# A shorter head for a fused stencil and feed-forward kernel: fewer stencil products on TensorE, one W1 block by an accumulating load, and neighbour sums moved to VectorE

### Which function is being tuned?

```python
du_dt = zX * lap_x + zY * lap_y + zR * y * (1.0 - y)      # y = x, reflect padding, per batch
even, odd = lt[:, ::2, :], lt[:, 1::2, :]                 # lt: tokens 1..16 of the stencil's output
m1 = (even[:, :4, :, None] * odd[:, :4, None, :]).reshape(Bx, Hx, Dx)
m2 = (even[:, 4:, :, None] * odd[:, 4:, None, :]).reshape(Bx, Dx, Hx)
h = einsum('bsd,hd->bsh', x, W1) + scale * einsum('bsd,bhd->bsh', x, m1) + b1
h = gelu(h, approximate=False)
out = einsum('bsh,oh->bso', h, W2) + scale * einsum('bsh,boh->bso', h, m2) + b2
x = x + out
```

### What does the change do?

- Tile 0 gets its centre term from ScalarE and VectorE (`scaled`, `mul`) instead of a fifth product; the diagonal for it is gone.
- Tile 2 is made by VectorE alone (`sums0`, `fin`, `tile`) instead of by two products. GpSimd adds the neighbours of tile 3.
- The layer-1 products of the first pair go by tiles of 128 tokens (`pair0`), as do the splits of the first half (`part0_h`, `part0_l`).
- The second W1 block is no longer loaded and then folded by VectorE: ScalarE writes the outer product (`outer(0, 1)`) and GpSimd issues a load that adds the weights to it.
- ScalarE's `nW` and `outer(0, 4)`, VectorE's `fold(0, 3)` and `w2l(0, 15)` and others change places; `fold(0, 15)` now stands ahead of `part_l(0, 6)`, and `ghL(0, 0, 7)` ahead of `scaled(1, 2)`.
- The neighbour sums of batch 1's tiles go from GpSimd to VectorE.
- In batches 1 to 7 `sum3` comes after `c22(b, 4)` and no longer ahead of the `w1lQ` before it; `scaled` of later batches waits for it.

```diff
 GpSimd
-            for i in range(2, NI):
+            sums3()
+            for i in range(1, NI):
                 add_W1(0, i)
             add_b2(0, 0)
-            for n in range(7):
-                side(1, n)
-                token(1, n)
             add_W1(1, 0)
-            side(1, 7)
-            token(1, 7)
...
+                if (b, i) == (0, 1):
+                    e.dma_start(flat(UVs[:, 2:4, :]), w1[1], accum_op=ALU.add).then_inc(d_raw1, 16)
+                    return
 TensorE
-                for d, k, src in ((1, 1, left), (1, 1, right), (0, 2, up), (0, 2, down), (3, 3, mid)):
-                    e.wait_ge(s_dg, k)
+                for d, src in ((1, left), (1, right), (0, up), (0, down)):
+                    e.wait_ge(s_dg, 2 - d)
...
+            def pair0(n):
+                e.wait_ge(s_tile, n + 1)
+                full(ph[2], 1, A11, n, True)
+                mm = full(ph[2], 3, A12, n, False)
...
+                full(ph[0], 0, A11, n, True)
+                mm = full(ph[0], 2, A12, n, False)
...
-            for n in (1, 2):
-                tokens0(n)
-                channels0(n).then_inc(s_sten, 1)
+            sums1().then_inc(s_sten, 1)
             even_row(1)
+            e.wait_ge(s_fold1, 1)
+            pair0(0)
             even_row(2)
-            e.wait_ge(s_fold1, 1)
-            e.wait_ge(s_tile, 2)
...
+            for n in range(1, 4):
+                pair0(n)
+
+            e.wait_ge(s_yht, 4)
             e.wait_ge(s_w1hB, 1)
 ScalarE
-            square(0)
+            e.wait_ge(s_zc, 4)
+            scaled(0, 0)
             scaled(0, 1)
             diagonals(0)
             scaled(0, 2)
+            diagonals(1)
+            outer(0, 1)
             scaled(0, 3)
-            diagonals(1)
             diagonals(2)
-            e.wait_ge(d_N, 16)
-            e.activation(nW, nM[:, 128:384], ACT.Identity, bias=zc[:, 1, 8:9], scale=zc[:, 0, 8:9]).then_inc(s_nw, 1)
             outer(0, 2)
+            outer(0, 3)
+            part0_h(0)
+            part0_h(1)
             e.wait_ge(s_row, 3)
             e.activation(EB2[:, :, :].rearrange("p a q -> p (a q)"), po[3][:, :], ACT.Copy).then_inc(s_rows2, 1)
-            outer(0, 3)
-            part_h(0, 0)
-            part_h(0, 1)
+            part0_h(2)
+            part0_h(3)
             w1h_plain(1)
...
             w2h(0, 15)
+            ghL(0, 0, 7)
             scaled(1, 2)
-            ghL(0, 0, 7)
 VectorE
-            tokens0(1)
-            channels0(1)
-            tokens0(2)
-            channels0(2)
+            sums1()
+            mul(0, 0)
+            sums0(2)
             tile0(0)
+            fold0()
             mul(0, 1)
-            sums0(3)
             tile0(1)
-            fold_W1(0)
             mul(0, 2)
-            tile0(2)
+            fin(0, 2)
+            tile(0, 2)
             mul(0, 3)
             fin(0, 3)
             tile(0, 3)
-            fold_W1(1)
-            part_l(0, 0)
-            part_l(0, 1)
+            part0_l(0)
+            part0_l(1)
             w1l_plain(1)
+            part0_l(2)
+            part0_l(3)
...
                 if i == 5:
                     part_l(0, 5)
+                    sums(1, 0)
                     mul(1, 0)
                     fin(1, 0)
-                elif i == 6:
-                    part_l(0, 6)
-                    scalars(1)
-                    tile(1, 0)
-                    mul(1, 1)
-                    fin(1, 1)
                 fold(0, 2 * i + 3, 0, 4)
 
+            part_l(0, 6)
+            scalars(1)
+            tile(1, 0)
+            sums(1, 1)
+            mul(1, 1)
             w2l(0, 15)
+            fin(1, 1)
             tile(1, 1)
             glL(0, 0, 7)
+            sums(1, 2)
...
                     c21(b, i - 1)
-                    if i == 4 and nxt:
-                        sum3(b + 1)
                     if i < 7:
                         w1lQ(b, i + 1)
...
                     c22(b, i)
+                    if i == 4 and nxt:
+                        sum3(b + 1)
```

More of the change, by code:

```diff
@@ L28, in adaln_ffn_kernel @@
             x0 = early.enter_context(nc.sbuf_tensor("x0", [128, 8, 1024], f32))
-            DG = early.enter_context(nc.sbuf_tensor("DG", [128, 4, 128], f32))
+            DG = early.enter_context(nc.sbuf_tensor("DG", [128, 3, 128], f32))
             wz = early.enter_context(nc.sbuf_tensor("wz", [128, 256], mybir.dt.bfloat16))
@@ L87, in adaln_ffn_kernel @@
         s_S1, s_S2, s_S3, s_S4 = sems("s_S1 s_S2 s_S3 s_S4")
-        s_sd, s_st = sems("s_sd1 s_sd2"), sems("s_st1 s_st2")
+        s_sd1, s_st1, s_yht, s_ylt = sems("s_sd1 s_st1 s_yht s_ylt")
         s_yh = sems(" ".join(f"s_yh{s}" for s in range(7)))
@@ L91, in adaln_ffn_kernel @@
         d_pk, d_N, d_ep, d_xs = sems("d_pk d_N d_ep d_xs")
-        d_raw, d_keep, d_back = sems("d_raw0 d_raw1"), sems("d_keep0 d_keep1"), sems("d_back0 d_back1")
-        s_rows2, d_f1, d_f2 = sems("s_rows2 d_f1 d_f2")
+        d_keep, d_back = sems("d_keep0 d_keep1"), sems("d_back0 d_back1")
+        s_rows2, d_f1, d_f2, d_raw0, d_raw1 = sems("s_rows2 d_f1 d_f2 d_raw0 d_raw1")
         d_e1, d_e2, d_td, d_us, d_vs, d_xr, d_xa = sems("d_e1 d_e2 d_td d_us d_vs d_xr d_xa")
@@ L107, in summed @@
         def summed(b, i):
-            return 8 * b + i - 1
+            return 8 * b + i
         def quads(b, i):
@@ L113, in parts @@
         def parts(b, s):
-            return b + 1 if s in (0, 1, 5, 6) else b
+            return b + 1 if s > 4 else b
         def steps(b, h, i):
@@ L152, in at_sum @@
         def at_sum(b, n):
-            return 8 * b + n - 2
+            return 8 * b + n - 1
         def at_mul(b, n):
-            return 8 * b + n
+            return 8 * b + n + 1
         def at_fin(b, n):
-            return 8 * b + n - 2
+            return 8 * b + n - 1
         def at_tile(b, n):
@@ L188, in adaln_ffn_kernel, with first4 @@
         parts_of = (A11, A12, S1, A11, A12, A21, A22)
+        def first4(y_, n):
+            return y_[:, 0:2, :, 128 * n:128 * n + 128].rearrange("p s c q -> p (s c) q")
         def yh_at(s):
@@ L347, in _ @@
             load_x0(3)
-            for i in range(2):
-                e.dma_start(UVs[:, 2 * i:2 * i + 2, :].rearrange("p h q -> p (h q)"), w1[i]).then_inc(d_raw[i], 16)
+            e.dma_start(flat(UVs[:, 0:2, :]), w1[0]).then_inc(d_raw0, 16)
             load_W2(0, 0)
@@ L499, in diagonal, with sums3 @@
                                        ALU.is_equal, 0.0, base=0, channel_multiplier=1)
[L501 to L508, removed]
+            def sums3():
+                mid, up, down, left, right = x_at(0, 3)
+                st, sd = sums_at(0, 3)
+                e.wait_ge(d_x[3], 16)
+                e.wait_ge(s_mt, 1)
                 e.tensor_tensor(sd, up, down, ALU.add).then_inc(s_md, 1)
-            def token(b, n):
-                mid, up, down, left, right = x_at(b, n)
-                st, sd = sums_at(b, n)
                 e.tensor_tensor(st, left, right, ALU.add).then_inc(s_mt, 1)
@@ L550, in _ @@
             diagonal(0, zt[:, 0, 0:1]).then_inc(s_dg, 1)
-            e.wait_ge(s_zc, 4)
-            diagonal(3, zc[:, 1, 0:1]).then_inc(s_dg, 1)
-            for i in range(2, NI):
+            sums3()
+            for i in range(1, NI):
                 add_W1(0, i)
             add_b2(0, 0)
-            for n in range(7):
-                side(1, n)
-                token(1, n)
             add_W1(1, 0)
-            side(1, 7)
-            token(1, 7)
             add_W1(1, 1)
@@ L587, in raw0, with sums1 @@
                 e.wait_ge(d_x[0], 16)
-                for d, k, src in ((1, 1, left), (1, 1, right), (0, 2, up), (0, 2, down), (3, 3, mid)):
-                    e.wait_ge(s_dg, k)
-                    mm = e.matmul(four(po[0][:, :]), DG[:, d, :], src, start=src is left, stop=src is mid)
-                return mm
[L593 to L599, removed]
+                for d, src in ((1, left), (1, right), (0, up), (0, down)):
+                    e.wait_ge(s_dg, 2 - d)
+                    mm = e.matmul(four(po[0][:, :]), DG[:, d, :], src, start=src is left, stop=src is down)
+                return mm
+            def sums1():
+                st, sd = sums_at(0, 1)
+                e.wait_ge(s_st1, 1)
+                e.matmul(four(po[1][:, :]), DG[:, 1, :], st, start=True, stop=False)
+                e.wait_ge(s_sd1, 1)
+                return e.matmul(four(po[1][:, :]), DG[:, 0, :], sd, start=False, stop=True)
             def even_row(j):
@@ L603, in even_row, with full @@
                     e.wait_ge(s_de, 4 * j + c + 1)
-                    mm = e.matmul((ph[1], ph[3], po[3])[j][:, 128 * c:128 * c + 128], ON[:, :], DE[:, j, c, :], start=True, stop=True)
+                    bank = (ph[1] if c < 2 else po[2], ph[3], po[3])[j]
+                    mm = e.matmul(bank[:, 128 * c:128 * c + 128], ON[:, :], DE[:, j, c, :], start=True, stop=True)
                 mm.then_inc(s_row, 1)
```

(88 more changed lines are left out.)

### Where does the old version spend its time?

The page is one execution under the profiler, slowest core; times in us unless marked ns, Lnnn a source line. Parts: engine busy times, 40 slices in busy tenths (PEclk is TensorE's granted clock), DMA queues, the critical chain, the costliest instruction groups (busy, mean ns, idle before and its releaser), DMA issues.

```text
span 1339.4 us, 17071 instructions
## 1 busy us (share of the span) xinstructions
PE 1333.8 (100%) x5878; PEld 1100.8 (82%) x5878; DVE 1036.4 (77%) x1761; ACT 794.2 (59%) x1370; POOL 273.3 (20%) x272
## 2 busy tenths in 40 slices
PE   9999999999999999999999999999999999999998
PEld 7887888888888888888888888888888888888887
DVE  8887799957898588976899768996689967665343
ACT  6654557645776457755577546675467754666432
POOL 1013222301333012320123201331022310232000
PEclk9999999999999999999999999999999999999999
DMA  7764288777777677775778767686767867676661
GB/s 243 189 160 150 53 213 215 205 202 196 191 205 207 204 209 192 198 209 180 209 194 222 188 203 208 190 216 177 228 180 203 214 183 204 161 191 164 172 196 48
DMA packets 140070, 253.52 MB, mean 189 GB/s; under 512 B 13648, under 2 KB 37456, under 8 KB 139984
## 3 DMA queue, kind: packets, MB, share of 16 engines
q1 hardware_dynamic: 122032, 201.43, 46.9%
q0 software_dynamic: 17376, 49.29, 21.9%
q10 hardware_dynamic: 576, 1.72, 0.3%
HBM read 189.34 MB, written 63.05 MB: 188 GB/s over the span
## 4 chain that ended last, share of the span: by engine, by line
PE 98%; DVE 1%; DMA 1%; POOL 0%; ACT 0%; issue 0%; POOLq 0%; DVEq 0%; SPq 0%
PE po L634 17%; PE po L636 17%; PE po L635 17%; PE ph L618 15%; PE ph L620 15%; PE ph L622 15%; PE ph L610 1%; DMA W2s<-in_w_dram 0%; PE ph L628 0%; PE po L590 0%; PE ph L661 0%; DVE W2l L1297 0%; DMA X<-in_xT_dram 0%; PE po L703 0%; DVE xr L1353 0%; PE ph L604 0%
## 5 line engine op out<-in xcount | busy, mean ns | idle before, releaser
L634 PE MATMUL po<-W2h,gh 128*128 128x512 f32 x1020 | 396.9, 389 | 0.8 <-DVE gl L1346 0.8
L636 PE MATMUL po<-W2h,gl 128*128 128x512 f32 x1020 | 396.8, 389 | 0.0
L635 PE MATMUL po<-W2l,gh 128*128 128x512 f32 x1020 | 396.8, 389 | 0.0
L618 PE MATMUL ph<-yh,W1h 128*128 128x512 f32 x896 | 348.6, 389 | 0.0
L620 PE MATMUL ph<-yl,W1h 128*128 128x512 f32 x896 | 348.6, 389 | 0.0
L622 PE MATMUL ph<-yh,W1l 128*128 128x512 f32 x896 | 348.5, 389 | 0.0
L634 PEld LDWEIGHTS po<-W2h,gh 128*128 128x128 f32 x1020 | 191.4, 188 | 40.9 <-issue 1.2
L636 PEld LDWEIGHTS po<-W2h,gl 128*128 128x128 f32 x1020 | 191.4, 188 | 39.8
L635 PEld LDWEIGHTS po<-W2l,gh 128*128 128x128 f32 x1020 | 191.4, 188 | 39.7
L618 PEld LDWEIGHTS ph<-yh,W1h 128*128 128x128 f32 x896 | 168.2, 188 | 35.1 <-DVE W1l L1239 0.2
L622 PEld LDWEIGHTS ph<-yh,W1l 128*128 128x128 f32 x896 | 168.2, 188 | 34.9
(11 more groups left out here) (122 smaller groups left out, 1388.7 us busy)
## 6 DMA issues: line engine op xcount, KB each, us to landing
W2s<-in_w_dram SPq DMA_DIRECT2D x124, 256.0 KB, 3.8
R<-in_w_dram POOLq DMA_DIRECT2D x62, 512.0 KB, 7.4
uv_scratch<-UVs SPq DMA_DIRECT2D x112, 256.0 KB, 4.2
UVs<-uv_scratch SPq DMA_DIRECT2D x112, 256.0 KB, 3.8
X<-in_xT_dram SPq DMA_DIRECT2D x56, 390.0 KB, 4.4
xr<-in_x_dram SPq DMA_DIRECT2D x16, 1024.0 KB, 5.5
xr<-in_b_dram POOLq DMA_DIRECT2D x16, 1024.0 KB, 10.9
out_dram<-xr SPq DMA_DIRECT2D x64, 256.0 KB, 2.4
```

What stands on the lines that cost most here:

```text
L618: e.matmul(bank[:, :], W1h[:, f, blk, wc], yh[:, q, c, :], start=first and c == 0, stop=False, skip_group_check=not first)
L634: e.matmul(po[t][:, :], gh[:, lt, st], W2h[:, k, :], start=i == 0 and lt == 0, stop=False)
L635: e.matmul(po[t][:, :], gh[:, lt, st], W2l[:, k, :], start=False, stop=False)
L636: return e.matmul(po[t][:, :], gl[:, lt, st], W2h[:, k, :], start=False, stop=i == NI - 1 and lt == 1)
```

### What were the times without the change?

| | |
|---|---|
| time, median of 3 runs (lowest, highest) | 1340.38 us (1339.84, 1341.73) |
| the profiled execution's own time | 1341.16 us |
| its span in the trace | 1339.4 us |
| TensorE matmul busy | 1333.8 us (100%) |
| VectorE busy | 1036.4 us (77%) |
| ScalarE busy | 794.2 us (59%) |
| GpSimd busy | 273.3 us (20%) |
| chain of work that ended last, by engine | TensorE 98%, VectorE 1%, DMA 1% |

### Faster or slower?

The edit hardly moved the run time (-0.19%).

The changed kernel takes 1337.94 us (median) against 1340.44 us before, 2.5 us less. The ratio is 0.9981 with a 95% interval of 0.9975 to 0.9987: faster, by 0.19%. Twenty of its 21 runs lie between 1337.42 and 1338.32 us (one run of 1480.04 us, at a granted clock of 0.85, is left out); the 21 runs of before spread from 1339.02 to 1341.76 us. The profiled execution took 1337.80 us with a span of 1335.6 us, 3.8 us less than the span of before, so the two profiled executions differ by more than the medians.

What follows compares the result with a forecast made beforehand. TensorE was taken to bound the kernel, gapless but for one 0.8 us wait. From 1340.4 us, less 2.6 (products) and 0.8 (wait), plus 0.6 (new waits), came 1337.6 us, range 1336.4 to 1339.3.

Steps and rivals of the forecast that it cites:

- The forecast of 2.6 us: TensorE in the head: three full-precision products, one of tile 0 and two of tile 2, go at 0.86 us each.
- the forecast was 0.8 us: TensorE's single wait, for the low part of pair 7's late gelu, was expected to go, saving 0.8 us.
- the two terms: The 2.6 us of products taken off TensorE in the head and the 0.8 us wait for pair 7's late gelu.
- the third term: Tighter head: 0.6 us of new TensorE waits, at ScalarE's second W1 block conversion and the first W2 product.
- the way to the other side: Second W1 block's accumulating load, behind GpSimd's tile 3 sums, lands several microseconds late, holding the conversion: 1341.5 us; slower 0.06.
- within 0.2%: Outcome case for the whole kernel: time within 0.2% of before, chance 0.46; faster by over 0.2% had 0.48.

### Why was the prediction nearly right, and where it missed?

The main cause of the measured gain is the three full-precision products of 512 columns that left TensorE in the head. TensorE has work nearly all the time, so what it no longer does comes off the end. Put back as work that nothing reads, they took 0.86 and 1.72 us, 2.58 us in sum, and the time rose from 1338.12 to 1340.09 us on the same chip. The forecast of 2.6 us for them held as the length of the work; what they were worth was 2.0 us by these medians, and 2.17 us between two traces with equally fast starts, as 0.4 us there fits into a new wait of the shorter head, told below. The rest of the gain is a wait of TensorE near 108 us that went away.

For that wait the forecast was 0.8 us. It held in direction and was slightly small: from start to start the wait, for VectorE's low part of the eighth pair's late gelu, had cost 0.98 us, and it is gone. With everything but the head changed, the kernel took 1339.72 against 1341.01 us, and the wait was gone there too. It also ties the two terms together, which the prediction did not see. With the head alone changed, the wait grew to 1.78 us and gave 0.8 us of the products back: 1339.09 against 1341.01 us. The wait is ended by a chain of loads and other engines that came only 1.6 us earlier there, while TensorE came 2.4 us earlier.

The mechanism behind that wait was named, but its two parts were not told apart. The prediction named GpSimd's neighbour sums for the next batch, beside which a VectorE subtraction took 3.62 us, and ScalarE's order beside it. With the sums back on GpSimd and the new orders kept, the subtraction took 3.24 us again and the input that the next scaling needs came at 105.54 us, where it came at 102.98 us in the changed kernel; but this wait stayed away, and 0.52 us of waiting came up at the next output addition. With only ScalarE's old order put back, 0.52 us of the wait returned. ScalarE's order is thus what passed the lateness on to TensorE at this place; the sums are what made the chain late.

The Trainium skill, page "SBUF — State Buffer", section "SBUF: two separate sides", says that VectorE with two SBUF inputs and a GpSimd operation that reads SBUF exclude each other for a whole instruction. The traces agree: the subtraction, which reads two SBUF operands, took 3.62 us while GpSimd's two sums ran from 84.97 to 87.81 us, and 0.68 us without them. The records do not show which of the two came first: in that trace the subtraction's record begins at 84.75 us, 0.22 us ahead of the sums, and ends 0.56 us behind them.

The step that failed is the third term, 0.6 us of new waits at ScalarE's conversion of the second W1 block and at the first W2 product. At these two places the wait measured zero in every trace with the new head. I had reckoned that the conversion would end near 21.4 us; it ended at 20.09 us, 0.55 us ahead of need. That is 2.0 us earlier than before (22.13 us), where the prediction had it 0.7 us earlier. In the kernel before, ScalarE had sat idle for 3.54 us until TensorE's rows for the third and fourth outer products were there; these rows began at 11.75 instead of 14.68 us now, the outer products at 13.56 instead of 15.77 us, so there was room for the one outer product more. Nor did the accumulating load of the second W1 block land several microseconds late, the way to the other side that the prediction named: ScalarE reached the conversion that reads it without idle time.

What the shorter head costs instead stood in no term. First, thirty-two products of 128 columns replace sixteen of 256 with as many columns in all, and the prediction put that at nothing; in traces where nothing waits they take 7.15 us against 6.91 us, 0.24 us more. Second, TensorE now comes so early to the first pair that it can wait for the first W1 block: the block's load has to land and VectorE has to add the outer product to it. In the changed kernel's trace that addition ended at 12.53 us and TensorE's weight load followed at 12.58 us. In two variants with the same head whose first products ran faster, the same stretch lost 0.3 us (with GpSimd's sums back) and 0.4 us (with ScalarE's order back).

That the time came out within 0.4 us of the forecast of 1337.6 us is therefore partly luck: 0.24 us of narrower products and 0 to 0.4 us of waiting for the first W1 block stand, by other causes, where the 0.6 us stood. With 2.58 and 0.98 us against them the traces give 2.9 to 3.3 us; the medians differ by 2.5 us in the first measurement and by 3.0 us in a second one. The 0.19% lies a hair inside the "within 0.2%" that had 0.46, and the interval of 0.13 to 0.25% covers both sides of that line. What is missing to 2.5 us stays open. Executions differ at the start: the same warm-up matmuls and four products of tile 0 took 8.13 us in one trace of the changed kernel, 8.57 us in another, and 7.47 us in the trace with the products put back. Whether the wait of about 1 us stands in all executions of the kernel before is not shown, as only one was profiled. The operand sum moved in the later batches was not tried alone; behind 113 us no wait of TensorE is in either trace.

### What carries over to other kernels?

Where one engine works without gaps, work taken off it shortens the kernel by its duration, as long as what feeds it still finishes ahead of need. Check every input of the shortened stretch, not only the one that was tightest before: here ScalarE's conversion finished 0.55 us ahead, but the first W1 block only 0.05 us, and in a faster start TensorE waited up to 0.4 us for it. Look down the trace for the next wait that is set by something else, because a head that ends earlier runs into it earlier: here 0.8 of 2.6 us went back into such a wait until its own chain was shortened. Count narrower products by their own records: the same columns in pieces half as wide took 0.24 us more. When a wait ends with an engine that was itself held by an unrelated load, look both at that engine's order and at what made the load late.

### What did the runs show of the hardware that was not expected?

The first matmuls differ from one execution to the next. The eight records of tile 0's four products took 3.44, 3.68, 4.03 and 4.12 us in the traces of kernels with the same head or that head with products added behind it; at 0.43 us each they would take 3.44 us. The extra time lies in the first two records: in the kernel before, the first product starts at 5.42 us and the next weight loads begin at 6.27, 6.92 and 7.35 us, 0.85, 0.65 and then 0.43 us apart. The granted clock is 1.00 in the rows of the first 6 us in these traces, its upper level of 2.4 GHz, so what made the difference is not shown. It is as large as a quarter of the effect that was studied.

Columns were not the whole price of the float32 products here: 64 records of 128 columns took 7.15 us where 32 records of 256 columns took 6.91 us.
